# Head-by-head second passes and a four-bank ring for row maxima in two attention streams

### What is the reference?

```python
def _attn(x, ctx, wq, wk, wv, wo, bo, heads):
    ...
    sim = jnp.einsum('bhid,bhjd->bhij', q, k) * scale
    a = jax.nn.softmax(sim, axis=-1)
    out = jnp.einsum('bhij,bhjd->bhid', a, v)
    out = out.transpose(0, 2, 1, 3).reshape(b, n, heads * dh)
    return out @ wo + bo
h1 = _ln(x, n1_g, n1_b)
x = _attn(h1, h1, q1, k1, v1, o1_w, o1_b, heads) + x
h2 = _ln(x, n2_g, n2_b)
x = _attn(h2, context, q2, k2, v2, o2_w, o2_b, heads) + x
h3 = _ln(x, n3_g, n3_b)
...
```

### What does the change do?

In the self and cross streams three things change together. The second pass and the exponential go head by head: one matmul and one exponential of 128x512 on one bank, in place of two matmuls and one exponential of 128x1024 on two banks. The heads rotate over banks 0, 1 and 2, and from the point where no maxima are left also over bank 3 and over two of banks 4 to 6. Items and flips rotate over four banks, 3 to 6, from the end of the lead on. And TensorE's order within a step becomes: two heads, four items, two heads, values, flip, in place of two heads, two items, two heads, one item, values, one item, flip. The first stream keeps its pairs and its three banks.

```diff
+def bank_uses(st):
+    st.bank, st.before = {}, {}
+    last, order = {}, [3] + list(SBANKS)
+    def take(ring, k, by):
+        b = next(n for n in order if n in ring)
+        st.bank[k], st.before[k], last[b] = b, last.get(b), by
+        order.remove(b)
+        order.append(b)
+    for c in range(len(st.steps) + 1):
+        ended, items = st.chunk(c)
+        if st is S_CROSS and c < st.lead:
+            for u in (2 * c, 2 * c + 1):
+                last[SBANKS[u % 3]] = ("item", 2 * (u + 1))
+            continue
+        ring = (3,) + SBANKS if st.single and c >= st.lead else SBANKS
+        for i, m in items:
+            take(ring, st.item_use[i, m], ("item", st.item_at[i, m] + 1))
+        if ended is not None:
+            take(ring, st.flip_use[ended], ("flip", ended + 1))
+
+def score_banks(st):
+    st.sbank, st.sbefore, last = {}, {}, {}
+    order = [0, 1, 2] + [b for b in (3,) + SBANKS if b != st.bank[st.flip_use[len(st.groups) - 1]]]
+    st.tail = len(st.steps) - st.lead + 2
+    for y in range(2 * st.all_pairs):
+        b = next(n for n in order if n < 3 or y >= 4 * st.tail)
+        st.sbank[y], st.sbefore[y], last[b] = b, last.get(b), y
+        order.remove(b)
+        order.append(b)
...
         def bank_free(k):
-            if k >= 3:
-                by, n = st.freed_by[k - 3]
+            if st.before[k] is not None:
+                by, n = st.before[k]
                 pe.wait_ge(st.score_free if by == "item" else st.flipped, n)
...
+        def score(i, t, j):
...
+            y = 2 * st.first_pair[i] + t * a.g + j
+            if st.sbefore[y] is not None:
+                pe.wait_ge(st.exp, 3 + st.sbefore[y] + 1)
+            elif y >= 3:
+                pe.wait_ge(st.score_free, st.all_items)
+            f = a.base(j)
+            nc.tensor.matmul(PS[:, st.sbank[y], 0:a.nq],
+                             k_view(g)[f:f + a.rows + 2, j // a.stack, t * 128:t * 128 + 128],
+                             q_view(g)[f:f + a.rows + 2, j // a.stack, :], start=True, stop=True).then_inc(st.pair, 1)
...
-            pe.wait_ge(st.exp, x + 3)
+            pe.wait_ge(st.exp, 2 * x + 5 if st.single else x + 3)
...
-                scores(*st.steps[s], p)
+                if one:
+                    scores(*st.steps[s], p)
+                else:
+                    score(*st.steps[s], 2 * p)
+                    if st is S_SELF and p:
+                        keep_busy(3)
+                    score(*st.steps[s], 2 * p + 1)
...
-                if st is S_SELF and s == 0:
-                    keep_busy(4)
-                if s + 1 < len(st.steps):
-                    scores(*st.steps[s + 1], 0)
-                maxima(st.chunks_at(s), 0, 2)
+                more = s + 1 < len(st.steps)
                 if st is S_SELF and s == 0:
                     keep_busy(2)
-                if s + 1 < len(st.steps):
-                    scores(*st.steps[s + 1], 1)
+                if more:
+                    score(*st.steps[s + 1], 0)
+                if more:
+                    score(*st.steps[s + 1], 1)
+                maxima(st.chunks_at(s), 0, 1)
+                maxima(st.chunks_at(s), 1, 2)
                 maxima(st.chunks_at(s), 2, 3)
+                maxima(st.chunks_at(s), 3, 4)
+                if more:
+                    score(*st.steps[s + 1], 2)
+                if more:
+                    score(*st.steps[s + 1], 3)
                 for p in range(2):
                     values(*st.steps[s], p)
-                maxima(st.chunks_at(s), 3)
                 flips(st.chunks_at(s))
...
                 act.wait_ge(st.used, x + 1)
+                if st.single:
+                    for half in range(2):
+                        act.wait_ge(st.pair, 2 * x + half + 1)
+                        nc.scalar.activation(probs[:, x % PRING, half, 0:a.nq], PS[:, st.sbank[2 * x + half], 0:a.nq],
+                                             ACT.Exp, scale=a.scale).then_inc(st.exp, 1)
+                    x += 1
+                    continue
```

More of the change, by code:

```diff
@@ L97, in __init__ @@
         self.name = name
+        self.single = name != "first"
         self.groups = []
@@ L103, in __init__ @@
         self.first_step, self.first_pair, pairs, k = {}, {}, 0, 0
-        self.item_use, self.flip_use, self.item_at, self.freed_by, items = {}, {}, {}, [], 0
+        self.item_use, self.flip_use, self.item_at, items = {}, {}, {}, 0
         for s, (i, t) in enumerate(self.steps):
@@ L112, in __init__ @@
                 self.item_at[i, m], items = items, items + 1
-                self.freed_by.append(("item", items))
             if t == 0 and i > 0:
                 self.flip_use[i - 1], k = k, k + 1
-                self.freed_by.append(("flip", i))
         self.flip_use[len(self.groups) - 1] = k
@@ L121, in __init__ @@
             self.negated_to.append(negated)
-        self.all_pairs = pairs
+        self.all_pairs, self.all_items = pairs, items
         self.lead = self.groups[0].a.lead
@@ L127, in pairs_to, with scored_to @@
         return self.first_pair[i] + self.groups[i].a.kt * self.groups[i].a.pairs
+    def scored_to(self, i):
+        return self.pairs_to(i) * (2 if self.single else 1)
     def chunks_at(self, s):
@@ L147 @@
 S_CROSS = Stream("cross", (A_CROSS,), 26)
+def bank_uses(st):
[26 more added lines that the diff above has]
+        order.append(b)
+for s in (S_FIRST, S_SELF, S_CROSS):
+    bank_uses(s)
+for s in (S_SELF, S_CROSS):
+    score_banks(s)
 def build(nc, ins, out_dram):
@@ L831, in sp_first @@
                 sp_load_m(sp, st, nm + 1)
-            sp.wait_ge(st.pair, st.pairs_to(i))
+            sp.wait_ge(st.pair, st.scored_to(i))
             if i + SLOTS < nm:
@@ L868, in sp_cross @@
         for i in range(SLOTS):
-            sp.wait_ge(before.pair, before.pairs_to(len(before.groups) - SLOTS + i))
+            sp.wait_ge(before.pair, before.scored_to(len(before.groups) - SLOTS + i))
             sp_load_k(sp, st.groups[i])
@@ L909, in flip_bank @@
             return OBANK
-        return SBANKS[st.flip_use[i] % 3]
+        return st.bank[st.flip_use[i]]
     def pe_attention(pe, st, side=None):
@@ L958, in item @@
             f = a.base(j)
-            nc.tensor.matmul(PS[0:a.qt, SBANKS[k % 3], 0:cn],
+            nc.tensor.matmul(PS[0:a.qt, st.bank[k], 0:cn],
                              q_view(g)[f:f + a.rows, j // a.stack, q * a.qt:(q + 1) * a.qt],
@@ L999, in scores @@
             mm.then_inc(st.pair, 1)
+        def score(i, t, j):
+            g = st.groups[i]
+            a = g.a
+            if t == 0 and j == 0:
+                pe.wait_ge(g.m_sem, g.m_loads)
+            y = 2 * st.first_pair[i] + t * a.g + j
[7 more added lines that the diff above has]
+                             q_view(g)[f:f + a.rows + 2, j // a.stack, :], start=True, stop=True).then_inc(st.pair, 1)
         def values(i, t, p):
@@ L1163, in reduce @@
             nc.vector.tensor_reduce((maxp if nch > 1 else negm)[0:a.qt, g.turn, o:o + 1],
-                                    PS[0:a.qt, SBANKS[k % 3], 0:a.chunks[c][1]],
+                                    PS[0:a.qt, st.bank[k], 0:a.chunks[c][1]],
                                     AX.X, ALU.max, negate=nch == 1).then_inc(st.score_free, 1)
@@ L1771, in _ @@
             for st in (S_FIRST, S_SELF, S_CROSS):
-                act.sem_inc(st.exp, 2)
+                act.sem_inc(st.exp, 3 if st.single else 2)
             act.wait_ge(loaded_a, ALL_A)
```

### What does the profiler show before the change?

How to read it: one execution, slowest core, us unless ns; L and a number is a source line. 1 busy time by engine, 2 the same in 40 slices (tenths; PEclk the granted TensorE clock), 3 DMA queues, 4 the chain that set the end, 5 groups by cost and what they waited for, 6 DMA issues and landing times.

```text
span 848.4 us, 11644 instructions
## 1 busy us (share of the span) xinstructions
PE 802.2 (95%) x4178; PEld 442.8 (52%) x4178; DVE 584.4 (69%) x1102; ACT 488.7 (58%) x748; POOL 127.5 (15%) x209
## 2 busy tenths in 40 slices
PE   4889999999999999999999889999999999999998
PEld 3777644444466675333335543333333333678888
DVE  4354668777584648899956579999999962693241
ACT  4543544445553552776777767767677678862130
POOL 5000103100005241100014500000000002640000
PEclk9998999999999999999999969999999999999999
DMA  8887577532302066222135502232222120200000
GB/s 288 272 272 216 166 221 250 161 100 64 112 19 71 3 216 189 77 76 76 40 61 90 190 12 57 58 57 54 45 50 62 39 73 40 78 1 1 32 0 32
DMA packets 31255, 83.18 MB, mean 98 GB/s; under 512 B 5205, under 2 KB 9245, under 8 KB 28639
## 3 DMA queue, kind: packets, MB, share of 16 engines
q1 hardware_dynamic: 30398, 79.71, 32.6%
q0 software_dynamic: 800, 2.73, 1.0%
HBM read 56.12 MB, written 25.89 MB: 97 GB/s over the span
## 4 chain that ended last, share of the span: by engine, by line
PE 70%; DVE 15%; DMA 6%; ACT 4%; issue 4%; SPq 1%; POOL 0%; ACTq 0%; DVEq 0%; POOLq 0%
PE PS L1016 20%; PE PS L959 15%; PE PS L633 8%; PE PS L996 7%; PE PS L1647 7%; DVE maxp L1163 5%; PE PS L1665 4%; DMA k_d<-split 3%; DVE negm L1163 3%; PE PS L1468 3%; ACT probs L1123 2%; DVE turned L1208 1%; DMA w_v<-in_Wv 1%; ACT act_t L1541 1%; DMA q_sl<-msplit 1%
## 5 line engine op out<-in xcount | busy, mean ns | idle before, releaser
L1123 ACT ACTIVATE probs<-PS 128x1024 f32<-128x1024 f32 (+1 forms) x336 | 310.6, 972 | 138.4 <-PE PS L996 135.4
L1163 DVE TENSOR_REDUCE maxp<-PS 128x1 f32<-128x512 f32 (+1 forms) x400 | 251.7, 679 | 41.0 <-PE PS L959 40.0
L959 PE MATMUL PS<-k_sl,q_sl 48*128 48x512 f32 (+2 forms) x592 | 221.2, 446 | 8.7 <-DVE maxp L1163 2.1
L996 PE MATMUL PS<-q_sl,k_sl 50*128 50x512 f32 (+3 forms) x672 | 201.1, 428 | 4.2 <-ACT probs L1123 2.7
L959 PEld LDWEIGHTS PS<-k_sl,q_sl 48*128 48x128 f32 (+2 forms) x592 | 101.1, 186 | 163.5 <-DVE maxp L1163 105.3
L1163 DVE TENSOR_REDUCE negm<-PS 128x1 f32<-128x512 f32 (+1 forms) x192 | 121.6, 678 | 20.9 <-PE PS L959 20.1
L996 PEld LDWEIGHTS PS<-q_sl,k_sl 50*128 50x128 f32 (+2 forms) x672 | 101.3, 189 | 49.4 <-ACT probs L1123 21.1
L1016 PE MATMUL PS<-probs,v2c 128*32 128x512 f32 x640 | 87.4, 616 | 1.0
L675 DVE TENSOR_TENSOR split<-PS,split 128x512 fp32r<-128x512 f32 (+3 forms) x54 | 34.8, 649 | 52.4 <-ACT split L650 52.1
L1016 PE MATMUL PS<-probs,v0c 128*64 128x512 f32 (+1 forms) x256 | 62.0, 605 | 0.0
L650 ACT CAST split<-PS 128x512 fp32r<-128x512 f32 (+3 forms) x54 | 29.9, 555 | 50.2 <-PE PS L633 32.4
(11 more groups left out here) (203 smaller groups left out, 1092.9 us busy)
## 6 DMA issues: line engine op xcount, KB each, us to landing
k_d<-split SPq DMA_DIRECT2D x20, 512.0 KB, 3.9
q_d<-split SPq DMA_DIRECT2D x12, 512.0 KB, 4.0
k_sl<-k_d SPq DMA_DIRECT2D x8, 640.0 KB
k_sl<-k_d SPq DMA_DIRECT2D x40, 128.0 KB, 5.6
q_sl<-q_d SPq DMA_DIRECT2D x40, 128.0 KB
k_sl<-k_d SPq DMA_DIRECT2D x20, 256.0 KB, 5.4
w_raw<-in_ff_w SPq DMA_DIRECT2D x3, 1280.0 KB, 6.9
k_sl<-k_d SPq DMA_DIRECT2D x8, 320.0 KB
```

The costliest lines, as they stand in the source:

```text
L959: nc.tensor.matmul(PS[0:a.qt, SBANKS[k % 3], 0:cn], q_view(g)[f:f + a.rows, j // a.stack, q * a.qt:(q + 1) * a.qt], k_view(g)[f:f + a.rows ...
L996: mm = nc.tensor.matmul(PS[0:sz, 2 * (x % 2) + half, 0:a.nq], k_view(g)[f:f + a.rows + 2, j // a.stack, t * 128:t * 128 + sz], q_view(g)[f ...
L1123: nc.scalar.activation(probs[0:a.size[t], x % PRING, :, 0:a.nq], PS[0:a.size[t], 2 * (x % 2):2 * (x % 2) + 2, 0:a.nq], ACT.Exp, scale=a.sc ...
L1163: nc.vector.tensor_reduce((maxp if nch > 1 else negm)[0:a.qt, g.turn, o:o + 1], PS[0:a.qt, SBANKS[k % 3], 0:a.chunks[c][1]], AX.X, ALU.max ...
```

### How long did it take before?

| | before |
|---|---|
| median of 3 runs | 851.36 us (850.87 to 861.33) |
| profiled execution, its time | 850.15 us |
| its span | 848.4 us |
| PE busy | 802.2 us (95%) |
| DVE busy | 584.4 us (69%) |
| ACT busy | 488.7 us (58%) |
| POOL busy | 127.5 us (15%) |
| first pass L959, all streams | 592 matmuls, mean 446 ns |
| second pass L996, all streams | 672 matmuls, mean 428 ns |
| maxima L1163, all streams | 592 reductions, mean 679 and 678 ns |
| exponentials L1123, all streams | 336, mean 972 ns |

### Faster or slower?

New time over old: 0.987, so faster.

The kernel after takes 844.43 us (median of 6 runs, 840.72 to 846.55) where the kernel before takes 852.53 us (median of 6, 848.59 to 861.33). The medians differ by 8.1 us, a quotient of 0.990; the ratio estimated from the fast executions is 0.987 with a 95% interval of 0.983 to 0.991. So the kernel is about 1% faster, clear of noise and well inside 2%. The profiled execution took 840.72 us, its span is 838.9 us, 9.5 us under the span before.

What follows compares the result with a forecast made beforehand. The prediction took VectorE as the only limit in steps with maxima and ScalarE as the limit in steps without. Its sum was 851.4 - 10 + 5 = 846.4 us, taken as 846.5, range 839.5 to 855.

Steps and rivals of the forecast that it cites:

- What limits the steps: Self and cross steps with maxima: TensorE writes four items ahead and gains slack, leaving VectorE as the only limit.
- its case for the other side: Steps with maxima: VectorE still waits once a step, TensorE waits on three single banks; no gain, tails cost 5 us, about 857 us.
- Size of the gain in steps with maxima: Self and cross steps with maxima: two thirds of VectorE's idle time (at most 5 + 9.7 us) goes, 10 us less.
- Steps without maxima: ScalarE is the limit; single exponentials at 0.57 us add 3.4 us in cross and 1.6 us in self.
- The old limit there: Steps without maxima before the change: ScalarE is the limit, busy 9.69 of 10 us; more banks cannot shorten its work.
- the expected loss of 5 us: Steps without maxima: four exponentials cost 2.28 us where two cost 2.0, over 12 cross and 8 self steps.
- the expected gain: Self and cross steps with maxima: 10 us less from VectorE's idle time.

### Why the prediction's total held and two of its steps did not

The main cause. The kernel is about 1% faster (852.53 to 844.43 us) because a step with maxima got shorter. TensorE now writes the four items of a step (first-pass matmuls whose row maxima VectorE takes) as one burst on four banks, ahead of the values, so that what else VectorE has to do mostly stays off TensorE's path. Before, a step is a loop of TensorE and VectorE (last item, its reduction 0.70 us, third item, values 1.00 us) of 2.70 us, and it stretches where the first values of a group wait until VectorE has transposed the output bank: 2.90 us for that step and 2.80 for the next. After, both take 2.67 us, as ordinary steps do. Over eight cross groups that is 2.9 of the 5.0 us gained (178.4 to 173.4 us); the 0.03 us of the ordinary steps give 1 us, and the rest comes from the steps with the flip (2.94 to 2.88 us) and with the second transposition (3.00 to 2.90 us, in four groups), where VectorE still shows. Six self groups went from 68.9 to 66.3 us. None of the parts does this alone: with single heads on four banks, and the items on three banks in the old order, these stretches took 178.3 and 68.9 us, as before (858.15 us in all, beside 854.88 for the kernel before); with four item banks in the old order 179.6 and 70.6 us (861.16 us in all, beside 852.21); in the new order with three item banks a cross step took 3.20 us in place of 2.71. Single heads are there to free the bank.

What limits the steps (wrong). The prediction took VectorE for the only limit after the change. It is not: the ordinary step is 2.67 us against 2.48 us of four chained reductions, and it is a new chain, first head's matmul, its exponential (0.61 us), fourth head's matmul in the same bank, values. With heads on three banks where no maxima are left and VectorE is nearly idle, the step was still 2.66 us. The old chain had been replaced by one 0.03 us shorter. The prediction had the wait of TensorE on its three single banks only in its case for the other side, with nothing gained and 857 us; the wait came and the gain came too. It was to be had from the change: heads on three banks, four a step, so the fourth waits for the first within the step. How much the wait costs is bounded by VectorE: over the eight cross groups it was busy 166.4 of 173.4 us, so without the chain at most 7 us more could go there.

Size of the gain in steps with maxima (about right, by a wrong route). The prediction counted on two thirds of VectorE's idle time, 10 us over 100 steps. Measured are 7.5 us over 88 of them; at the same rates (0.078 and 0.107 us a step) 100 would give 8.7 us. In cross VectorE's idle time fell only by a third, from 10.3 to 7.0 us; the rest of the 5 us is VectorE's busy time, 168.0 to 166.4 us, probably since fewer reductions start out of a gap (such a one is recorded with 0.69 us, a chained one adds 0.62).

Steps without maxima (wrong). The prediction added 5 us for single exponentials at 0.57 us each, on a line through 384 and 1024 elements. Forty of 512 took 19.70 us, 0.49 each. Neither point of the line was a spacing. Two of 384 took 0.93 us with the tail of the last one, which alone is recorded with 0.49 us, so the second followed after 0.44 and not 0.465. The 1.00 us of 1024 came from a chain that was held up, as said below; where the next was ready it followed after 0.92 us. A line through 0.44 and 0.92 gives 0.54 us for 512 elements, nearer but still too much; an exponential of 384 reads two banks of 192 elements each, which may be the rest, but no run varied that. In the kernel after a single exponential lasts 0.60 us (median), but follows the one before after 0.49. The Trainium skill, "Perfetto Trace Analysis", section "Optimizing Scalar/DVE Operations", says that a ScalarE operation on PSUM is busy about 51 ns beyond its data, while its profiled latency holds about twice that, as half overlaps with the next instruction. The trace agrees that the recorded length is longer than the spacing, but the part that overlaps is 0.11 us here, about twice the 51 ns; the measured spacing is the one to use. That split exponentials are nearly free was shown alone: they made the old kernel's cross end 0.7 us longer and its time the same (ratio 1.002, 0.998 to 1.007).

The old limit there was also misread. ScalarE looked full before (9.69 of 10 us), yet a step took about 2.01 us, and two exponentials of 1024 in a row elsewhere take 1.94 us including the tail, so 0.92 us apart or 1.84 us a step. The chain of waits before shows why: once in two steps (4.02 us) it leaves ScalarE for TensorE, at the end of an exponential, for a pair of heads in the freed banks, the values and another pair (0.51 + 0.99 + 0.44 us). The profile shows no idle time of ScalarE there, so the share of the wait is inferred. The banks that the change adds where no maxima are left were given no value in the prediction; without them a step took 2.66 us in place of 1.96, the granted clock fell to 0.50 at the end of cross, and the kernel took 862.87 us. With them a step of 1.96 us is as long as four single exponentials at 0.49, and TensorE is as full (9.85 of 10 us). So the expected loss of 5 us was no loss (from the last flip the end of cross went from 23.05 to 22.75 us), and the expected gain was a little too large. The two errors do not cancel: 5 us of loss that did not come, less about 1.3 us of gain that did not come either, make 3.7 us. The forecast was 4.9 us under before, the medians give 8.1. That the time still lies in the range is owed to its width, 839.5 to 855 us, more than to the reasoning. The spans (9.5 us) also hold a start of cross 1.95 us shorter, which is a matter of the clock in that execution: the kernel without extra banks at the end, with the same instructions in that stretch, took 22.0 us for it where the kernel after took 19.6 and the kernel before 21.6.

What stays open: whether the clock falls more often at the start of self because of the changed dummy matmuls there. In two of the experiments it had begun to fall before 340 us, where all kernels do the same work, but no run changed only those matmuls. Nor was a way found to break the chain through the first exponential: the fourth head's matmul put between the halves of the values made a step 3.53 us, and no run gave the steps with maxima a fourth bank for heads beside four for items, which with the output's bank would be nine of eight.

### What carries over to other kernels?

Write the loop of a step down (which result frees which bank, and what stands behind it in the queue) for the changed kernel as for the old one; the longest loop is the step, and busy shares of 95% do not say whose loop it is. Put the work that frees slowly ahead of the long block, not behind it, and give it one bank for each use within a step: order and bank count are worth something only together. Take the price of a smaller instruction from the spacing in a chain whose next instruction was ready, never from the length of one; a chain without gaps is not enough, as the exponentials of 1024 show (1.00 us apart where they waited for banks, 0.92 where they did not).

### What did the runs show of the hardware?

- Matmuls with 128 rows and 32 columns of four heads ran side by side: four heads' values took 1.07 us as a block, two heads' 1.05 us. The Trainium skill, "TensorEngine Tiling (Array Packing)", section "Tiling Modes", lists four tiles of 128x32 that work independently, and the trace agrees with it; what had not been expected is that cutting such a block in two, with a matmul of another shape between, adds 0.86 us to each step.
- Halving ScalarE's exponentials from two banks to one cost about 0.03 us each: they follow each other at 0.49 us, where two of 1024 in a row take 1.94 us, of which the second's own length is 1.02, so 0.92 us apart, 0.46 a half.
- TensorE's granted clock fell from 1.00 to 0.50 at the end of cross in the kernel without extra banks there. Ahead of the fall TensorE was busy 11.5 of 14.4 us, idle for about 0.5 us once a step; in the kernel after, where it was busy 24.03 of 24.56 us, the clock stayed at 1.00. But it also stayed at 1.00 in stretches with about as much idle time: 106.9 of 128.1 us busy with three item banks, and 16.3 of 20 us busy at the end of self in the kernel without extra banks. What made the difference is not shown. Where it fell, a step went from 2.66 to 4.13 us.
